# A two-stack macaron kernel: exponentials taken straight from PSUM, GpSimd placement, attention rebuilt between the stacks, new instruction orders

## The diff under test

Four things change together.

- The scores are not copied out of PSUM any more. VectorE takes the negated row maximum, multiplies it by the query's inverse norm into a small `exp_bias` (128x8), and ScalarE computes the exponential from PSUM with that norm as its scale and `exp_bias` as its bias: 8 instructions of 128x64 for a unit, where one of 128x512 stood. VectorE's subtraction and GpSimd's `scale_scores` go. The factor of 8 goes into the identity that spreads the key norms. `probs`, `row_max`, `row_sum` and `inv_sum` have two buffers.
- The own blocks go into the band by one GpSimd product of the transposed blocks, broadcast over the four positions, with a 0/1 selector (128 x 1024 elements), where ScalarE made three copies and VectorE one. ScalarE's copies of the past blocks inside the band come after it.
- The attention between the stacks is rebuilt: the weights are multiplied together beforehand (during the layer norm), which leaves one product for the queries and one for u; 3 tiles of 128 queries are computed instead of 4, since the core's own queries are chosen before the scores; row sums come from the exponential's accumulator; the turn, the copy and the last product go tile by tile; the second layer norm follows in two parts.
- The lists of all engines are laid anew, and the last tiles' `spread_keys`, `hide`, `key_products` stand elsewhere in them.

```diff
 # PE
+            def turn_weights():
+                pe.wait_ge(late_in, LATE)
+                pe.wait_ge(o_saved, GROUPS * STACK_STEPS)
+                for i, which in enumerate((WK, WQ, WV, WA)):
+                    last = mm(psum[:, 5, P * i:P * (i + 1)], attn_w[:, which, :], identity[:], start=True, stop=True)
+                last.then_inc(w_turned, 1)
...
             def attention():
-                wk_, wq_, wv_, wa_, wb_ = (attn_w[:, i, :] for i in range(5))
                 z = Z[:, 1:1 + S]
-                mm(psum[:, 0, :], wk_, z, start=True, stop=True).then_inc(a_k, 1)
-                mm(psum[:, 1, :], wq_, z, start=True, stop=True).then_inc(a_q, 1)
-                mm(psum[:, 2, :], wv_, z, start=True, stop=True).then_inc(a_v, 1)
...
+                for c in range(2):
+                    pe.wait_ge(n_done, 3 + c)
+                    mm(p_q[:, chunk(c)], A_pairs[:, 2 * P:3 * P], z[:, chunk(c)], start=True, stop=True).then_inc(a_q, 1)
                 for j in range(TILES):
-                    last = mm(psum[:, 4, P * j:P * (j + 1)], A_v[:, P * j:P * (j + 1)], wb_, start=True, stop=True)
+                    last = mm(p_u[:, P * j:P * (j + 1)], z[:, P * j:P * (j + 1)], A_pairs[:, P:2 * P], start=True, stop=True)
                 last.then_inc(a_u, 1)
-
-                pe.wait_ge(a_akd, 1)
                 pe.wait_ge(a_qd, 1)
-                for i in range(TILES):
-                    mm(psum[:, i, :], A_q[:, P * i:P * (i + 1)], A_ak, start=True, stop=True).then_inc(a_scores, 1)
+                for i in range(QUERY_TILES):
+                    mm(psum[:, 1 + i, :], A_q[:, QUERIES + P * i:QUERIES + P * (i + 1)], z, start=True, stop=True)\
+                        .then_inc(a_scores, 1)
...
+                turn_probs(0)
+                turn_probs(1)
+                attend(0)
+                turn_probs(2)
+                attend(1)
+                attend(2)
...
             def scores(w):
...
-                need(pe, shifted, w)
+                need(pe, expd, w)
...
             def heads(w):
...
-                pe.wait_ge(placed, 2 * (w + 1))
-                pe.wait_ge(placed_too, w + 1)
+                pe.wait_ge(placed, w + 1)
+                pe.wait_ge(placed_own, w + 1)
 # ACT
-            def place_own(w):
-
-                m = w // GROUPS
-                act.wait_ge(transposed, w + 1)
-                need(act, valued, w)
-                for q in range(PLACED_TOO, min(WPT, WINS[m])):
-                    rows, nj = slice(WIN * q, WIN * (q + 1)), with_window(m, q)
-                    last = run(band[rows, 0:nj, :, WIN * q:WIN * (q + 1)].rearrange("p j h t -> p h j t"),
-                               by_head(w)[rows, :, 0:nj, 1, :], ACT.Copy)
-                last.then_inc(placed, 1)
...
+                act.wait_ge(placed_own, w + 1)
                 for q in range(1, min(WPT, WINS[m])):
...
             def exponentials(w):
-                act.wait_ge(scaled, w + 1)
-                used = TL[w // GROUPS] * GH
-                run(probs[:, 0:used, :], probs[:, 0:used, :], ACT.Exp, scale=QK_SCALE * ROOT_UP ** 2).then_inc(expd, 1)
+                tl = TL[w // GROUPS]
+                act.wait_ge(biased, w + 1)
+                need(act, transposed, w - 1)
+                for h in range(GH):
+                    for j in range(tl):
+                        r = tl * h + j
+                        last = run(probs[:, w % 2, r, :], score_rows(w)[:, r // (2 * tl), r % (2 * tl), :], ACT.Exp,
+                                   bias=exp_bias[:, w % 2, r:r + 1], scale=inv_norm[:, w % 2, 0, j, h:h + 1])
+                last.then_inc(expd, 1)
 # DVE
-                v.tensor_tensor(probs[:, 0:used, :].rearrange("p (b r) s -> p b r s", b=2), banks,
-                                by_bank(row_max).unsqueeze(3).to_broadcast([P, 2, used // 2, 2 * WIN]),
-                                ALU.subtract).then_inc(shifted, 1)
+            def scale_max(w):
...
+                v.tensor_tensor(by_head(exp_bias), by_head(row_max),
+                                inv_norm[:, w % 2, 0, 0:tl, :].rearrange("p j h -> p h j"), ALU.mult).then_inc(biased, 1)
 # POOL
-            def scale_scores(w):
...
-                tt(by_head, by_head, inv.unsqueeze(3).to_broadcast([P, GH, tl, 2 * WIN]),
-                   ALU.mult).then_inc(scaled, 1)
...
+            def place_own(w):
+
+                used = GH * TL[w // GROUPS]
...
+                pool.wait_ge(transposed, w + 1)
+                need(pool, valued, w)
+                need(pool, placed, w)
+                own = probs_t[:, 0:used, 1, :].unsqueeze(2).to_broadcast([P, used, WPT, WIN])
+                here = head_sel[:, 0:WPT].unsqueeze(1).unsqueeze(3).to_broadcast([P, used, WPT, WIN])
+                tt(band[:, 0:used, 0:P].rearrange("p r (q t) -> p r q t", q=WPT), own, here, ALU.mult).then_inc(placed_own, 1)
...
 # the lists: POOL's as an example, one unit's worth
+                unit(normalise_probs, u - 2)
+                unit(rotate_keys, u)
+                unit(place_own, u - 2)
+                unit(add_key_squares, u + 1)
+                unit(split_weights, u)
+                unit(rotate_queries, u)
+                unit(add_query_squares, u + 1)
```

More of the change, by code:

```diff
@@ L53 @@
 FIRST_MASK, NEXT_MASK = range(2)
-PLACED_TOO = 1
 NORMS = 2 * CTL * GH
+QUERY_TILES = TILES - 1
+QUERIES = S - QUERY_TILES * P
+LN_PARTS = [[(0, CT), (CT, S - CT)]] * 2 + [[(QUERIES, CT), (QUERIES + CT, S - QUERIES - CT)]]
 GELU_TABLES = "gelu_and_others"
@@ L224, in macaron @@
         v_flat = V[:].rearrange("p r j f -> p (r j f)").rearrange("p (i s) -> p i s", s=S)
-        A_k, A_q, A_v, A_ak, A_u = (v_flat[:, i, :] for i in range(5))
-        A_probs = v_flat[:, 5:9, :]
+        A_turned, A_pairs, A_q, A_u = (v_flat[:, i, :] for i in range(4))
+        A_probs = v_flat[:, 5:5 + QUERY_TILES, :]
         A_probs_t = heads_out[:].rearrange("p i s -> p (i s)").rearrange("p (i s) -> p i s", s=S)
-        N_centred, N_squares = v_flat[:, 9, :], v_flat[:, 10, :]
+        N_centred, N_squares, N_spare = (v_flat[:, i, :] for i in (9, 10, 11))
         mask_in = v_flat[:, 4:4 + MASKS, :]
@@ L277, in macaron @@
             sem("n_" + s) for s in ("mean", "centred", "squared", "var", "logged", "guessed", "rstd", "spread", "done"))
[L278 to L282, removed]
+        x_updated, x_masked, x_chosen, x_added = sem("x_updated"), sem("x_masked"), sem("x_chosen"), sem("x_added")
+        a_q, a_qm, a_qd, a_u, a_ud = (sem("a_" + s) for s in ("q", "qm", "qd", "u", "ud"))
+        w_turned, w_turned_kept, w_paired, w_paired_kept, w_joined, w_joined_kept = (
+            sem("w_" + s) for s in ("turned", "turned_kept", "paired", "paired_kept", "joined", "joined_kept"))
+        a_scores, a_max, a_exp, a_isum, a_norm, a_tr, a_trd, a_out = (
+            sem("a_" + s) for s in ("scores", "max", "exp", "isum", "norm", "tr", "trd", "out"))
         out_stored = sem("out_stored")
@@ L315, in shifted_by_one, with score_rows @@
             return state[rows, START[n]:START[n] + TOK[n]]
+        def score_rows(w):
+            used = TL[w // GROUPS] * GH
+            return pS[:, :, 0:used * WIN].rearrange("p b (r s) -> p b r s", s=2 * WIN)
         LOW, HIGH = slice(0, D // 2), slice(D // 2, D)
@@ L436, in layer_norm @@
+                if k:
+                    join_weights()
                 pe.wait_ge(consts_in, CONSTS)
                 for c in range(2):
-                    pe.wait_ge(n_rstd, 2 * k + c + 1)
-                    spread_by_token(psum[:, 2 + c, 0:CT], ln_rows[:, CTL * c:CTL * (c + 1)], CT).then_inc(n_spread, 1)
+                    spread_of(k, c)
+            WK, WQ, WV, WA, WB = range(5)
+            turned = lambda i: A_turned[:, P * i:P * (i + 1)]
+            TURNED_K, TURNED_Q, TURNED_V, TURNED_A = range(4)
@@ L458, in attention, with turn_probs @@
-                pe.wait_ge(a_ud, 1)
-                for i in range(TILES):
+                for i in range(QUERY_TILES):
+                    mm(psum[:, 1 + i, :], A_q[:, QUERIES + P * i:QUERIES + P * (i + 1)], z, start=True, stop=True)\
+                        .then_inc(a_scores, 1)
+                def turn_probs(i):
                     pe.wait_ge(a_norm, i + 1)
                     for j in range(TILES):
-                        last = mm(psum[:, 4 + j, P * i:P * (i + 1)], A_probs[:, i, P * j:P * (j + 1)], identity[:],
+                        last = mm(psum[:, 5 + i, P * j:P * (j + 1)], A_probs[:, i, P * j:P * (j + 1)], identity[:],
@@ L463, in attention, with attend @@
                                   start=True, stop=True)
[L464 to L469, removed]
+                    last.then_inc(a_tr, 1)
+                def attend(i):
+                    pe.wait_ge(a_ud, 1)
+                    pe.wait_ge(a_trd, i + 1)
+                    for j in range(TILES):
+                        last = mm(attended(i), A_u[:, P * j:P * (j + 1)], A_probs_t[:, j, P * i:P * (i + 1)],
```

(92 more changed lines are left out.)

329 lines of the change are left out of this document (180 added, 149 removed).

## What the kernel has to compute

```python
x = x + 0.5 * ffn_stack(layernorm(x))      # 6 layers, below
x = x + attn(layernorm(x))                 # one full attention, S=512, D=128
x = x + 0.5 * ffn_stack(layernorm(x))      # the same 6 layers again
# ffn_stack, each of 6 layers (DIM 128, 16 heads of 64, windows of 32 tokens):
q, k, v = split(shift_tokens(x) @ Wqkv)
q, k = l2norm(q) * qs, l2norm(k) * ksc     # then rotary with a scale
sim = einsum(q, k of this and the past window) * 8.0, masked
x = softmax(sim) @ v @ Wo + x
a, gate = split(layernorm(shift_tokens(x)) * g + b @ W1 + b1)
x = (a * gelu(gate)) @ W2 + b2 + x
# attn: k = x Wk', q = x Wq', v = x Wv'; ak = k Wa'
# alpha = softmax(q ak'); out = alpha (v Wb')
```

## Where the time went without the edit

| what | before |
|---|---|
| time, median of 3 runs | 983.97 us (979.88 to 1028.72) |
| the profiled execution | 980.21 us, span 978.4 us on its slowest core |
| PE busy | 877.9 us (90%) |
| DVE busy | 758.2 us (77%) |
| ACT busy | 723.5 us (74%) |
| POOL busy | 603.2 us (62%) |
| granted PE clock by fortieths of the span | 9 or more tenths, but 7 7 5 6 8 8 8 8 in the eight slices from 465 us on |

### One profiled run, no edit

How to read it: one execution, slowest core, us unless ns; L and a number is a source line. 1 busy time by engine, 2 the same in 40 slices (tenths; PEclk the granted TensorE clock), 3 DMA queues, 4 the chain that set the end, 5 groups by cost and what they waited for, 6 DMA issues and landing times.

```text
span 978.4 us, 31430 instructions; the slowest of 8 cores (970.1 to 978.4 us)
## 1 busy us (share of the span) xinstructions
PE 877.9 (90%) x11774; PEld 700.0 (72%) x11774; DVE 758.2 (77%) x1877; ACT 723.5 (74%) x1753; POOL 603.2 (62%) x655
## 2 busy tenths in 40 slices
PE   5989999999999999999778889999988988989885
PEld 4767777777777777777654667788777777777764
DVE  4798888888888889889624387787887987978862
ACT  3487888787888887877843347887788888887874
POOL 7686766857758758668500266567665775677530
PEclk9999999999999999999877568888999999999995
DMA  8300200310120030020300020030020200400000
GB/s 239 105 3 2 88 25 2 81 32 2 28 85 1 3 110 3 2 92 12 118 0 1 1 89 2 3 110 3 30 82 3 87 25 2 132 3 2 2 2 8
DMA packets 17493, 39.60 MB, mean 40 GB/s; under 512 B 2112, under 2 KB 6208, under 8 KB 17216
## 3 DMA queue, kind: packets, MB, share of 16 engines
q1 hardware_dynamic: 17344, 37.60, 12.5%
HBM read 37.41 MB, written 0.18 MB: 38 GB/s over the span
## 4 chain that ended last, share of the span: by engine, by line
issue 44%; POOL 41%; ACT 5%; PE 5%; DVE 2%; DMA 1%; POOLq 0%; SPq 0%; ACTq 0%; DVEq 0%
POOL square_sums L1355 9%; POOL q_rotated L1396 8%; POOL k_rotated L1389 8%; POOL probs L1374 7%; POOL wqk_split L1344 5%; POOL probs L1381 3%; POOL wv_split L1344 2%; ACT band L849 1%; DMA wv<-w_v_dram 1%; ACT squares L855 1%; DVE q_terms L1141 1%; ACT band L833 1%; PE psum L525 1%; PE psum L599 1%; PE psum L561 1%
## 5 line engine op out<-in xcount | busy, mean ns | idle before, releaser
L1355 POOL TENSOR_TENSOR square_sums<-squares 128x256 f32<-128x256 f32 (+2 forms) x192 | 122.3, 647 | 204.7 <-ACT squares L855 203.0
L1374 POOL TENSOR_TENSOR probs<-probs,inv_norm 128x512 f32<-128x512 f32 (+1 forms) x96 | 91.8, 956 | 88.1 <-DVE probs L1129 87.6
L479 PE MATMUL psum<-xs,wqk_split 128*128 128x256 f32 (+2 forms) x384 | 128.4, 334 | 4.2 <-ACT xs L789 3.4
L1141 DVE SCALAR_TENSOR_TENSOR q_terms<-psum,vecs,rotary 128x512 f32<-128x512 f32 (+2 forms) x192 | 118.9, 661 | 14.6 <-ACT squares L855 8.1
L1141 DVE SCALAR_TENSOR_TENSOR k_terms<-psum,vecs,rotary 128x512 f32<-128x512 f32 (+2 forms) x192 | 119.0, 660 | 13.5 <-ACT squares L855 13.2
L1172 DVE SCALAR_TENSOR_TENSOR khat<-k_rotated,head_slot,psum 128x512 f32<-128x512 f32 (+2 forms) x192 | 118.5, 657 | 12.7 <-PE psum L536 12.2
L833 ACT ACTIVATE band<-probs_t 32x256 f32<-32x256 f32 (+1 forms) x288 | 109.3, 380 | 19.0 <-DVE probs_t L1107 14.6
L855 ACT ACTIVATE squares<-psum 128x512 f32<-128x512 f32 (+2 forms) x192 | 96.7, 528 | 31.7 <-PE psum L482 30.1
L1381 POOL TENSOR_TENSOR probs<-probs,inv_sum 128x512 f32<-128x512 f32 (+1 forms) x96 | 89.8, 936 | 48.5 <-DVE inv_sum L1098 48.4
L482 PE MATMUL psum<-xs,wqk_split 128*128 128x256 f32 (+2 forms) x384 | 114.0, 297 | 4.8 <-DVE xs L1059 3.3
L525 PEld LDWEIGHTS psum<-head_sel,square_sums 128*128 128x128 f32 (+1 forms) x672 | 90.6, 196 | 37.4 <-issue 17.6
(11 more groups left out here) (135 smaller groups left out, 1910.9 us busy)
## 6 DMA issues: line engine op xcount, KB each, us to landing
wqk<-w_qk_dram SPq DMA_DIRECT2D x48, 256.0 KB, 4.9
wv<-w_v_dram SPq DMA_DIRECT2D x12, 512.0 KB, 6.3
wo<-w_o_dram SPq DMA_DIRECT2D x12, 512.0 KB, 8.1
w<-w_dram SPq DMA_DIRECT2D x12, 341.0 KB, 3.4
w<-w_dram SPq DMA_DIRECT2D x12, 192.0 KB, 4.8
rotary<-rot_dram SPq DMA_DIRECT2D x2, 1024.0 KB, 12.4
rotary<-rot_dram SPq DMA_DIRECT2D x1, 2048.0 KB, 7.7
V<-mask_dram SPq DMA_DIRECT2D x1, 768.0 KB, 11.4
```

The lines of the kernel that those rows point to most:

```text
L479: mm(out, high, xs[:, 0, 0:TOK[n]], start=True, stop=False)
L1141: last = v.scalar_tensor_tensor(out=dst[:, half::2, 0:TOK[n]], in0=src[:, half, 0:TOK[n]].unsqueeze(1).to_broadcast([P, 2, TOK[n]]), scala ...
L1355: tt(square_sums[:, qk, 0:t], squares[:, qk, 0, 0:t], squares[:, qk, 1, 0:t], ALU.add).then_inc(sq_added, 1)
L1374: tt(by_head, by_head, inv.unsqueeze(3).to_broadcast([P, GH, tl, 2 * WIN]), ALU.mult).then_inc(scaled, 1)
```

## Forecast, written ahead of the run

The prediction took TensorE (PE) to bound the stacks and the middle to be serial. It summed 13 us from attention, 7 from PE's idle time and 3 from layer norm and clock to 23: 984 to 961 us, range 938 to 986.

## Measured

Run time went up by 5.9%.

The changed kernel took 1,040.29 us (median of 4 runs, 1,034.62 to 1,053.65), the kernel before 981.92 us on the same occasions. The ratio is 1.0587, 95% interval 1.053 to 1.0644: slower by 5.9%. The ratio leaves out the longest run of either kernel; in that of the changed kernel one die ran at a lower clock than the other. I had predicted 961 us.

A forecast was written before the change was run, and what follows sets the result against it.

The forecast's parts named there:

- The middle: Serial attention between the stacks, estimated at 12 us, saves 13; second layer norm and earlier PE clock return save 3 more.
- GpSimd's product: Per unit in the stacks: 2.1 to 2.5 us added, 1.07 us lost, GpSimd busy share from 69% to about 82%.
- the step that failed: ScalarE per unit in the stacks: eight exponentials at 230 ns add 1.84 us, 1.87 us removed, so no change.
- The chain from scores to heads: Inside the units of the stacks: the chain was to keep its length.
- PE's idle time: In the stacks: PE idles about 10 us per 200 us; looser lists were to win back 7 us altogether.
- The rival: Stacks: placement and scores waiting for exponentials cost PE 0.5 us in 96 units, about 1,009 us; slower by over 2%: 0.15.

## Review

### Why the prediction was wrong

**The main cause.** The change slowed the kernel because the eight exponentials of 128x64 take more ScalarE time than the one of 128x512 that they replace: 209.0 us of it in the kernel instead of 52.1 with one. With one exponential put back for a unit (from PSUM, without the row's scale and bias) and all else of the change kept, the kernel took 962.1 us instead of 1,040.3. With useless exponentials of about the same length (a group of 177.5 us) added to that kernel it took 1,036.0 us when they stood behind the real one and 1,041.2 us when they stood ahead. So neither the PSUM source nor the wait of the row sums for the exponentials is needed for the loss: time in ScalarE's list is enough.

**The middle: the mechanism right, the size a little high.** I said 25 us of attention would become 12 and that 3 more would follow; the trace shows 25.3 become 11.8, and 38.5 become 21.8 between the stacks. With the new middle alone the kernel took 968.6 us against 982.3 for the kernel before, 13.7 us less, where my terms for it came to 16.

**GpSimd's product: a little shorter than said, and not the harm by itself.** I said 2.1 to 2.5 us for it; it took 1.9. I named it as the possible harm. It still stands in the kernel with one exponential, which took 962.1 us. With the copies of before in its place the changed kernel took 1,104.0 us, 64 us more.

**ScalarE: the step that failed.** I said that it gains eight exponentials of an estimated 230 ns and loses as much, "no change". Two things were wrong with it.

The size: they take 2.48 us of a unit, 310 ns each from one to the next, not 230; a single one lasts 419 ns in the record. I interpolated between a 128x16 instruction of 187 ns and a 128x512 one of 624. Both have constants for scale and bias in the source, while the new ones read both from SBUF; no run here separates that from the rest. The Trainium skill ("ScalarE: Activation LUTs", section "What ACT_TABLE_LOAD costs") gives 186 ns plus 0.833 ns for an element with immediate scale and bias, about 93 ns more for each pointer operand, and 93 ns of overlap from one to the next. By it an estimated 425 ns for one, and 332 from one to the next; the trace agrees with the first (419) and is a little below it for the second (310). By that estimate the exponentials would have been 2.7 us of a unit, and ScalarE would not have come out even.

The meaning: I took ScalarE's 82% busy share as slack and priced only PE's matmuls. On the whole ScalarE's busy time rose by just 26.7 us (723.5 to 750.2), for the own copies went (109.3 us), and yet the kernel lost 58. Less ScalarE time was what the new arrangement needed: with one exponential ScalarE is busy for 602.2 us and the kernel takes 962.1, and each extra on ScalarE that was tried cost 64 to 131 us for 109 to 178 us of work. Why the kernel before could bear 723.5 us is read from its waits and not tested: there ScalarE placed the own blocks itself right behind the transpose and waited 14.6 us for it; after, it waits 85.0 us for GpSimd's product, and its squares, copies and next exponentials wait with it. The wait alone is not the loss, since it is 74.3 us with one exponential too.

**The chain from scores to heads: missed as well.** I said that it keeps its length. From a unit's first matmul of the scores to its first product with V it took 14.5 us before and 15.4 after, in the mean over units 5 to 44 of the first stack; with one exponential 14.4, with the useless ones added behind or ahead 15.6.

**PE's idle time: the wrong sign.** I gave the looser lists 7 us of it. Of the 200 us from 240 on, PE stood idle for 9.7 before and for 19.4 after; with one exponential for 7.6, so that this gain does exist, but only there: that kernel took 6.5 us less than the one with the new middle alone.

**The rival.** I put the slower ending at 1,009 us, by 0.5 us for each unit, and blamed the placement and the scores that wait for the exponentials. The unit did lose about 0.7 us (the two stacks lasted 37.1 and 33.9 us longer, over 96 units), but from the exponentials' length; in the trace of the changed kernel PE waits only 1.8 us in all for exponentials ahead of the scores.

**How ScalarE's time reaches PE** can be read in part from the time from the start of one unit's exponentials to that of the next unit's. A step has four such turns; the table has their means over nine steps of the first stack, in us, on the slowest core of each trace.

| kernel | a step | its four turns |
|---|---|---|
| before | 38.8 | 11.3, 11.1, 8.2, 8.2 |
| the change | 41.7 | 10.6, 12.2, 9.2, 9.8 |
| the change with one exponential | 38.3 | 8.9, 12.3, 8.6, 8.6 |
| the same, useless ones behind it | 42.8 | 11.5, 12.0, 9.4, 9.9 |
| the same, useless ones where ScalarE waits for the product | 46.0 | 10.4, 17.7, 8.4, 9.4 |

In the changed kernel the last two turns take 9.18 to 9.19 and 9.80 to 9.81 us in every one of these steps, as a chain of fixed length would. They are the turn that the chain of work shows: the exponentials, the squares behind them, GpSimd's sums of squares, the normalisation behind those in its list, the product and ScalarE's past copies.

I took ScalarE's wait in that turn for free room: useless exponentials put exactly there should have cost 13 to 48 us, and the kernel took 1,092.9 us, 131 more than without them. They changed the last two turns little (8.6 and 8.6 us to 8.4 and 9.4). The turn that holds the feed-forward grew from 12.3 to 17.7 us. In one such turn (from 266.5 to 283.7 us) GpSimd's product had ended at 274.5, ScalarE came to its past copies only at 279.3, and the useless exponentials then held these up until 281.9. Without them ScalarE waits for the product in 62 of the 96 units, 74.3 us in all; they are a group of 177.7 us.

**What stays open** is why that turn grew by 5.4 us where one filling lasts 2.1, and why the first turn of the changed kernel is 10.6 us and not 8.9. No run has the eight exponentials with both the placement and the lists of before, so their price there is not known. That the new lists are the fault is not so: with the lists of before the new operations took 1,259.2 us, and with the new lists and one exponential 962.1.

### What to carry to other kernels

Price an instruction by rows of the same form: here eight exponentials of 128x64, with a scale and a bias read per row, took 2.48 us for the elements that one of 128x512 with constants had taken 0.62 us for. Merging scale and maximum into the exponential saved a pass on VectorE and one on GpSimd and was still a loss. An engine that was busy for four fifths, in lists that wait on each other, had no slack to spend. A wait that stands in two thirds of the units is not free room in all of them: look at it unit by unit before something is put there. When a change joins a serial middle with a new inner loop, take the middle alone first: here it was worth 13.7 us by itself.

### What the runs showed of the hardware that was not expected

A product of 128x8 on VectorE with two operands in SBUF ends with GpSimd's instruction beside it. In the trace of after (timeline: start, duration, engine, line):

```profile
310.04 1.91 POOL L1498 TENSOR_TENSOR band<-probs_t,head_sel 128x1024 f32<-128x1024 f32 x1
...
310.70 1.27 DVE L1265 TENSOR_TENSOR exp_bias<-row_max,inv_norm 128x8 f32<-128x8 f32 x1
```

One ends at 311.95, the other at 311.97. Of the kernel's 96 such products 73 started while a GpSimd instruction ran, and 69 of these ended within 0.03 us of its end; the 23 others took 161 to 169 ns. With one operand in PSUM the product took 165 ns in the mean. The Trainium skill ("SBUF — State Buffer", section "SBUF: two separate sides") says that a VectorE operation with two SBUF inputs and a GpSimd operation that reads SBUF exclude each other for the whole instruction; the trace agrees.

The granted PE clock was lower in the kernels in which PE idled most, though not in strict order. From 100 to 440 us it was 1.00 in the kernel before, where PE was busy for 323.6 of 340 us, 0.98 after (307.4), 0.95 with the useless exponentials behind the real one (308.1), 0.90 with the copies put back in the new lists (302.6) and 0.86 with the new operations in the old lists:

```profile
100.00:440.00 340.00, 275.36 (x3505) 219.06 (x3502) 209.57 (x455) 222.52 (x577) 196.80 (x173) 0.86 0.08 25
```

There it switches between two levels, 2.4 and 1.2 GHz. From 195 to 202 us, for example, it was 0.50, the lower one, and PE was busy throughout; in the 10.2 us ahead, at 0.98, PE had been busy for 5.7 us.

So part of a loss is PE's own time. With the new operations in the old lists PE is busy for 994.9 us with the 11,786 matmuls for which it takes 885.1 in the changed kernel, and with the copies put back for 934.7, which is 50 of the 68 us by which the span of that kernel is longer. The changed kernel has it too: with one exponential PE is busy for 861.6 us, so 23.5 of the 72.3 us between these two spans are the same matmuls taking longer, and 48.8 are PE standing idle.
